# Attention step: the weighted sums at two places of the step in place of four

### Which function is being tuned?

```python
x = x + 0.5 * ffn(layernorm(x))      # 8 experts, top 2, gate scores as weights
x = x + attention(layernorm(x))      # 16 heads of 8 channels, rotary q and k
x = x + 0.5 * ffn(layernorm(x))
# attention, per head:
scores = q @ k.T / sqrt(8); scores = where(causal, scores, -inf)
out = softmax(scores) @ v
```

### What was edited?

`weighted` is called for key tiles 0 and 3 at place 3 and for 1 and 2 at place 7, where it was called for one tile each at places 3, 5, 7 and 9. The end of the accumulation, and the signal to ScalarE, move from tile 3 to tile 2.

```diff
         MAX_AT = 3
+        PV_AT = {MAX_AT: (0, 3), MAX_AT + 4: (1, 2)}
...
+            LAST_KEYS = PV_AT[max(PV_AT)][-1]
+
             def weighted(half, par, t, j):
...
                     last = nc.tensor.matmul(pv[32 * hh:32 * hh + VW, j * P:T], v_win[:, par, j, HG * t + hh, :],
-                                            prob[t % 2][:, at:at + width], start=(j == 0), stop=(j == C - 1))
-                if j == C - 1:
+                                            prob[t % 2][:, at:at + width], start=(j == 0), stop=(j == LAST_KEYS))
+                if j == LAST_KEYS:
                     last.then_inc(pv_psum, 1)
...
-                    if k in (3, 5, 7, 9) and exists(*behind):
-                        weighted(*behind, k // 2 - 1)
+                    if exists(*behind):
+                        for j in PV_AT.get(k, ()):
+                            weighted(*behind, j)
```

### What does the profiler show before the change?

One profiled execution on the slowest core, in us unless ns is written; L12 is line 12 of the kernel. 1 busy time (PEld: TensorE's weight loads), 2 busy tenths in 40 slices (PEclk: granted clock), 3 DMA queues, 4 the chain that ended last, 5 costly groups with the idle time before them and its releaser, 6 DMA issues.

```text
span 638.4 us, 15622 instructions
## 1 busy us (share of the span) xinstructions
PE 575.3 (90%) x4144; PEld 362.8 (57%) x4144; DVE 528.7 (83%) x2248; ACT 367.4 (58%) x708; POOL 242.7 (38%) x495
## 2 busy tenths in 40 slices
PE   2998988988977699999989998999997899999997
PEld 1877867866864234444334443344433388888786
DVE  4789889889887899898968987899895168888886
ACT  3554645545531467776656767567675755555552
POOL 2126535635543554544433444345343411111110
PEclk9998988988996699999989999899998999999999
DMA  8921011065065113323222223233000000000001
GB/s 238 215 61 50 2 49 49 0 134 113 0 139 110 51 43 75 78 77 77 54 63 59 66 65 76 46 69 76 2 3 2 3 0 18 18 16 16 16 18 33
DMA packets 27052, 36.38 MB, mean 57 GB/s; under 512 B 6680, under 2 KB 21016, under 8 KB 26776
## 3 DMA queue, kind: packets, MB, share of 16 engines
q1 hardware_dynamic: 24632, 34.70, 22.7%
q10 hardware_dynamic: 2368, 1.12, 0.6%
HBM read 27.02 MB, written 8.39 MB: 55 GB/s over the span
## 4 chain that ended last, share of the span: by engine, by line
PE 63%; DVE 21%; issue 9%; ACT 4%; DVEq 1%; DMA 1%; POOL 0%; SPq 0%; ACTq 0%; POOLq 0%
PE bank L348 13%; PE bank L474 11%; PE bank L460 10%; PE bank L440 9%; PE bank L334 4%; PE bank L335 4%; PE bank L336 4%; DVE bank L952 4%; PE bank L313 3%; DVE acc L873 3%; ACT prob L690 2%; DVE hit L832 2%; PE bank L484 2%; DVE row_max L952 2%; DVE x L873 1%
## 5 line engine op out<-in xcount | busy, mean ns | idle before, releaser
L952 DVE CUSTOM_DVE_ANT_0 bank<-bank,mask 128x512 f32<-128x512 f32 (+3 forms) x512 | 237.7, 521 | 29.4 <-PE bank L440 20.3
L690 ACT ACTIVATE prob<-bank 128x512 f32<-128x512 f32 x320 | 178.0, 597 | 90.9 <-PE bank L460 86.4
L1103 POOL TENSOR_SCALAR_AFFINE_SELECT prob<-prob 128x256 f32<-128x256 f32 x256 | 99.7, 406 | 152.6 <-ACT prob L690 151.7
L440 PE MATMUL bank<-kst,qst 96*128 96x512 bf16 (+3 forms) x512 | 127.1, 313 | 16.7 <-DVE row_max L952 11.5
L873 DVE SCALAR_TENSOR_TENSOR acc<-bank,weight,acc 128x128 f32<-128x128 f32 x384 | 111.3, 344 | 28.2 <-PE bank L348 26.1
L460 PE MATMUL bank<-qst,kst 128*128 128x512 bf16 (+3 forms) x512 | 125.7, 308 | 5.3 <-ACT prob L690 4.8
L348 PEld LDWEIGHTS bank<-w,hidden 128*128 128x128 f32 x768 | 99.8, 194 | 9.9 <-issue 2.2
L348 PE MATMUL bank<-w,hidden 128*128 128x128 f32 x768 | 103.4, 279 | 0.4 <-DVE acc L873 0.4
L614 ACT ACTIVATE hidden<-bank,b 128x512 f32<-128x512 f32 x96 | 65.7, 690 | 65.4 <-PE bank L336 65.3
L474 PE MATMUL bank<-prob,v_win 128*9 128x512 f32 (+3 forms) x1024 | 94.4, 443 | 0.0
L460 PEld LDWEIGHTS bank<-qst,kst 128*128 128x128 bf16 x512 | 40.8, 98 | 86.0 <-ACT prob L690 55.6
(11 more groups left out here) (99 smaller groups left out, 722.1 us busy)
## 6 DMA issues: line engine op xcount, KB each, us to landing
kst<-qk_parts_dram SPq DMA_DIRECT2D x96, 96.0 KB
qk_parts_dram<-qk_parts SPq DMA_DIRECT2D x48, 128.0 KB, 2.3
qst<-qk_parts_dram SPq DMA_DIRECT2D x64, 64.0 KB
qst<-qk_parts_dram SPq DMA_DIRECT2D x32, 96.0 KB
qst<-qk_parts_dram SPq DMA_DIRECT2D x64, 32.0 KB
out<-x SPq DMA_DIRECT2D x8, 256.0 KB, 2.3
qst<-in_pad SPq DMA_DIRECT2D x2, 896.0 KB
kst<-in_pad SPq DMA_DIRECT2D x2, 896.0 KB
```

The source lines that it names most:

```text
L440: last = nc.tensor.matmul(sm[S_USES[k]][:, col:col + width], qst[par][0:MAX_ROW, h, i * P:(i + 1) * P], kst[par][0:MAX_ROW, h, 0:width], s ...
L690: nc.scalar.activation(prob[t % 2][:, k * T:(k + 1) * T], st[k % 2][:, :], ACT.Exp, scale=SCALE).then_inc(st_taken, 1)
L952: last = nc.vector.tensor_tensor_reduce(out=scores, in0=scores, in1=mask[:, T - width:T], scale=1.0, scalar=NEG, op0=ALU.add, op1=ALU.max, ...
L1103: nc.gpsimd.affine_select(out=out, in_=out, compare_op=ALU.is_ge, fill=0.0, base=0, pattern=pattern, channel_multiplier=-1).then_inc(causa ...
```

### What were the times without the change?

| what | value |
|---|---|
| time, median of 3 runs | 636.27 us (635.59 to 637.55) |
| profiled execution | span 638.4 us |
| TensorE, VectorE, ScalarE, GpSimd busy | 575.3, 528.7, 367.4, 242.7 us |
| attention, stretch 240 to 260 us: TensorE, VectorE, ScalarE busy of 20 us | 19.65, 19.40, 15.17 |
| one step (starts of the sums of key tile 1, 245.57 and 253.93 us) | 8.36 us |
| the four places of sums in it, start to the next matmul | 0.98, 0.76, 0.55, 0.33 us |
| transpose of the row maxima before the first place (line 449) | 0.17 us to the next matmul |
| ScalarE idle before the exponentials, all 320 | 90.9 us, 86.4 of it until line 460 |

### What did the forecast say?

The prediction took the loop of exponentials, blocks and restarts to bound the step: 8.51 us against 8.36, with the row-maxima wait 8.7 to 8.85, so 11 to 15 us more over about 31 steps: 647 us, range 638 to 660.

### Did it help?

Change in run time: +2.7%.

The kernel with two places takes 653.55 us (652.70 to 654.45) against 636.91 us (635.59 to 639.51) for the kernel before beside it: ratio 1.0267, 95% interval 1.0234 to 1.0300, that is 16.6 us slower.

The account below looks back on a forecast made before the run.

Parts of the forecast that it names:

- Saved work on TensorE: TensorE, per step: removing two of four places of sums saves 0.4 us, if the second tile streams without a gap.
- the change from bf16 to float32: TensorE, around the sums: changing to float32 and back costs an estimated 0.2 us per place; 0.31 us instead of 0.22 before.
- The loop through ScalarE: ScalarE's exponentials with two places of 1.19 us and restarts of 0.43 us: 8.51 us per step, against 8.36.
- The wait at place 7: The score bank ahead of the second place of sums waits for VectorE to free its bank: 0.2 to 0.35 us.
- The count of steps: About 31 attention steps, each 0.35 to 0.5 us longer, make the kernel 11 to 15 us slower.
- The other side: Rival: ScalarE and VectorE keep enough banks ahead, TensorE alone sets the step; 13 us gained, 623 us; chance 0.13.

### Why was the prediction right, and where it was not?

**The main cause.** A step has ten places, and at each TensorE computes two banks of scores, one for ScalarE's exponentials and one for VectorE's row maxima. With the sums at two places, TensorE waits at place 7 of a step for VectorE to free a bank of scores, 0.45 us (the two banks of that place start 0.67 us apart, where 0.22 is usual), and the second block of weighted sums, 1.20 us long, stands behind that wait; ScalarE, which has only two banks for its exponentials, gets its next one after both. An edit that only swaps the banks of places 4 and 5, so that place 7's bank is the one freed three places earlier and not two, brings the starts to 0.23 us apart and the kernel to 1.0024 times the kernel before (0.9997 to 1.0051), from 1.0267 (1.0234 to 1.0300) on the first chip; in the traces the attention steps take 283.49 us before the change, 297.49 after it and 285.11 with the swap. The same swap in the kernel with four places gives 1.0020 (0.9999 to 1.0041): it is the wait that costs, and not the bank order as such. The wait thus accounts for about nine tenths of the 16.6 us. An ordinary step keeps 0.11 to 0.26 us of its 0.55 to 0.72 with the swap, which the step with the output projection makes up in part, as it becomes 0.21 us shorter than before.

**Saved work on TensorE: right in size, and worth nothing.** The prediction took the second tile of a block to stream behind the first without a gap, for blocks of about 1.19 us; both take 1.20. The four places of sums took 2.62 us to the matmul behind them, the two take 2.40, and two gaps of 0.09 us are gone: the 0.4 us of the prediction. It put the gaps down to the change from bf16 to float32, and that is not what the traces show: the float32 matmuls of the output projection, over all 128 columns, start 0.22 us behind a bf16 bank (268.39 to 268.61 in the kernel after), while the sums, 9 columns wide and four heads side by side, start 0.31 behind. The Trainium skill ("TensorEngine Tiling (Array Packing)", section Key Properties) says that a change of tiling mode drains TensorE; the trace agrees, with 0.31 us in place of 0.22 ahead of the sums and no such gap inside a block, though no run here changes the tiling alone.

**The loop through ScalarE: right in form.** The prediction summed a loop of exponentials, two blocks and two restarts of 0.43 us to 8.51 us without the wait at place 7. With that wait taken away by the swap of banks, the ordinary steps took 8.46 to 8.64 us. Restarts in the trace after are 0.43 us (bank at 246.16, exponential at 246.59). On TensorE the loop shows as waits for a bank of exponentials at places 6, 7 and 9, 0.57 us of a step that the kernel before does not have; they take back what the merged sums save. This part is read from traces; no run removed it by itself.

**The wait at place 7: right in kind, too small.** It was put at 0.2 to 0.35 us and measured 0.45. VectorE starts on a bank some 0.57 us after TensorE does (in the trace after, 246.39 to 246.96, and 0.59 at 250.29 to 250.88), so behind a long block it is late with places 4 and 5. The prediction had the step at 8.7 to 8.85 us; the ordinary steps took 8.84 to 9.10. What the prediction did not name is that the kernel before had such a wait too, 0.29 us at place 9, and that it is gone after the change; that a wait of 0.44 us costs an ordinary step little when it stands behind the block was seen with the second block moved to place 6 (8.43 to 8.60 us).

**The count of steps: wrong the other way.** The prediction multiplied by 31 equal steps. One step in four holds the output projection as well, and there the change costs mostly 0.19 us only (10.31 against 10.12), and the last three steps take 0.33 us less altogether. With the loop and the wait as measured, 31 equal steps would have lost 8.51 + 0.45 - 8.36 = 0.60 us each, 18.6 us; all 31 together lost 14.0 in the two traces, and the medians differ by 16.6. So the 11 to 15 us of the forecast, 647 us, came near 653.55 in part by luck: the wait was too small and the number of steps that pay for it too large, and the two errors work against each other.

**The other side, refuted.** The strongest case for a gain, 623 us (31 x 0.4 is 12.4 us, which makes it 624), wanted TensorE alone to set the step. In the trace after, the sums of a step take TensorE 0.2 us less, and TensorE, VectorE and ScalarE all wait more: ScalarE 112.6 us ahead of the exponentials in place of 90.9, VectorE 47.3 us ahead of the row maxima in place of 29.4.

The Trainium skill ("Perfetto Trace Analysis", section Optimization Strategy) reads a gap that repeats on the engine that should be busy as a possible sign of too few buffers for the next tile. The trace agrees in part: the gap of about 0.45 us comes back in each ordinary step, and it goes away with no more banks than before, by another order of the three.

### What carries over to other kernels?

Before merging pieces of work on an engine that also feeds others, write out the loop of waits with the number of banks between the engines: a saving on the producer is only real if the consumers' banks last through the longer block. Where buffers rotate unevenly, find the place with the shortest distance to its last use, and keep it away from just ahead of a long block; here another order of the same three banks took the ratio from 1.0267 to 1.0024, 2.4%, without one instruction more. And weigh steps of different make separately before multiplying by their number, and add up the whole stage, not one sequence.

### What did the runs show that was not expected?

A block of sums may be moved out of the wait's way and still lose: with the second block at place 6 in place of 7 the kernel took 1.0193 times as long as the kernel before. The ordinary steps fell to 8.43 to 8.60 us, but the step with the output projection rose to 10.68, because the projection's input is copied by ScalarE behind an exponential that the block now holds up (TensorE 0.51 us idle). And the merging that saves the busiest engine 0.22 us of sums and two gaps of 0.09 in a step came to nothing even with the wait removed: 1.0024 with two places and 1.0020 with four, with the same bank order.
